# Four stages and a general path of a graph network in one block, with semaphores between the stages

## The chip, the cores and the metric

The kernel runs on one core of a Trainium2 chip. Its time is the device time of one execution in microseconds (us), and lower is better. The core's engines are TensorE (PE in the rows; PEld is its weight load), VectorE (DVE), ScalarE (ACT), GpSimd (POOL) and SyncE (SP), which here only issues transfers. A q behind a name (SPq, PEldq) is the engine's instruction queue. The engines run in parallel and wait for each other at semaphores.

## The reference

Two layers of a graph network over 100000 nodes of 128 features and 50000 edges, sorted by destination. Cut to what is computed:

```python
def gin(x, src, dst, mlp):
    agg = segment_sum(x[src], dst, num_segments=100000)
    return mlp(x + agg)

def sage(x, src, dst, W_self, W_neigh, b):
    summed = segment_sum(x[src], dst, num_segments=100000)
    deg = segment_sum(ones(src.shape[0]), dst, num_segments=100000)
    neigh = where(deg[:, None] > 0, summed / maximum(deg, 1.0)[:, None], 0.0)
    return x @ W_self + neigh @ W_neigh + b

mlp1 = lambda h: relu(h @ w1 + b1) @ w2 + b2      # 128 -> 256 -> 256
mlp2 = lambda h: relu(h @ w3 + b3) @ w4 + b4      # 256 -> 256 -> 128
h = maximum(layernorm(x), 0)
x = x + gin(relu(gin(h, src, dst, mlp1)), src, dst, mlp2)
h = maximum(layernorm(x), 0)
x = x + sage(relu(sage(h, src, dst, Ws1, Wn1, c1)), src, dst, Ws2, Wn2, c2)
```

## The kernel before

**Tiles.** The nodes go in 200 groups of 500, as 125 partitions with 4 places each. A setup works out from the sorted edges, for each group, three windows: which source row each of 125 slots fetches (`idx_all`), which node it is added to (`loc_all`) and with what weight (`wgt_all`). It also writes a verdict into the one element `whole`: 1 if all edges fit the windows, which they do here, and 0 if not.

**Stages.** Four stages, `phase1` to `phase4`, one for each half layer, run over the 200 groups. In each of them SyncE loads the group's own rows (`move`, L475, two transfers for one buffer: 112 partitions and 13) and stores results; GpSimd gathers the windows' rows with three indirect transfers (`gathers`, L463); VectorE and ScalarE prepare and split operands; TensorE transposes (L425), adds the windows by one-hot products (L434, L444) and multiplies by the weights (L393 to L395). Buffers are rings of four, so four groups' loads are under way. A stage reads what the one before it has stored in device memory (`h1_rows`, `x1_rows`, `h2_rows`), gathered rows from any group, so it can begin only when the last store has landed. Loads ahead of the first group: in the first and third stage four of about 0.25 MB; in the second and fourth four of 0.5 MB (448 + 52 KB) and four of 0.25.

**Blocks.** Each stage opens a `Block` of its own (`with ExitStack() as own`, L488, L696, L927 and L1071). At a block's end every engine drains, GpSimd collects all five and releases them. Then each engine enters the next block and asks for the verdict anew (`when`, L470): it loads `whole` from SBUF into a register and branches.

**Opening of a stage.** Buffers that TensorE transposes are 128 partitions high, and of these 125 are loaded; VectorE zeroes partitions 96 to 128 of all four first. In stages 1, 2 and 4 SyncE waits for that (`s_zero`) before it issues all loads of the first four groups at once. In stage 3 VectorE waits itself, since it writes these buffers (`hn`). In stages 3 and 4 VectorE also copies the gathers' indices, behind the memsets; in 1 and 2 GpSimd copies its own (L459).

**General path.** Behind the four stages stand 14 more blocks for the verdict 0: windows by node, four summations over edges with two blocks each, degrees, and the four stages once more. Here all are skipped: each engine that has instructions in a block loads the verdict, jumps over its part and meets the others at the barrier. TensorE has parts in eight of the 14: four short loops of `sum_over_edges` and the four stages.

## Time and profile before

| | us |
|---|---|
| median of three runs (4955.46 to 4958.76) | 4957.06 |
| the profiled execution | 4959.22 |
| its span, first to last instruction | 4957.5 |
| TensorE busy, share of the span | 4694.1, 95% |
| VectorE | 4141.3, 84% |
| GpSimd | 3272.1, 66% |
| ScalarE | 3051.2, 62% |

The mean granted clock of TensorE was 0.988 of full. A share is an average over the setup, four stages and the empty blocks, which have different limits, so the stretches have to be read apart. In the timeline's rows the first number is the start in us from the span's start, the second the time from the first to the last end of the instructions that the row merges (x4 means four of them), and the brackets hold how long the engine had been idle and what ended it; for SPq rows the second number is the time over which transfers were issued.

### The profile page before, as it was taken

The page shows a single profiled execution, that of the slowest core. Times are in us where ns is not written, and L with a number is a line of the kernel's source. Part 1 is how long each engine was busy: PE and PEld are TensorE (multiplying, and loading weights), DVE is VectorE, ACT ScalarE, POOL GpSimd, SP SyncE. Part 2 cuts the span into 40 slices and gives each one's busy share as a digit, 9 for nine tenths or more (in the row PEclk, how much of TensorE's full clock was granted, in tenths as well). Part 3 has the DMA queues.
Part 4 walks back from the last instruction along what each step waited for, and adds up shares of the span by engine and source line. Part 5 has one row for each costly group of instructions (what it writes and reads, how often), then busy time and mean ns, then how long its engine had stood idle before and what let it go on. Part 6 is the DMA issues. An engine that isn't in the chain of part 4 may idle for free. (4 is left out here: it accounts for less than half of the span.)

```text
span 4957.5 us, 114691 instructions
## 1 busy us (share of the span) xinstructions
PE 4694.1 (95%) x32062; PEld 4336.4 (87%) x32062; DVE 4141.3 (84%) x13725; ACT 3051.2 (62%) x4815; POOL 3272.1 (66%) x2849
## 2 busy tenths in 40 slices
PE   0899999999899999999999899999989999999996
PEld 0799999999888888888888899999988888888886
DVE  6899999999789999999998788888876666666664
ACT  0799999999767777777776344444434444444443
POOL 3777777777566666666664788888866666666663
PEclk9999999999999999999999899999999999999998
DMA  0455555555477777777775667666668888888884
GB/s 22 125 151 153 151 149 150 153 152 149 135 183 193 191 192 191 191 193 192 193 190 155 167 191 191 191 191 192 190 172 212 215 217 216 216 215 217 217 216 126
DMA packets 561573, 880.23 MB, mean 178 GB/s; under 512 B 265432, under 2 KB 274836, under 8 KB 561494
## 3 DMA queue, kind: packets, MB, share of 16 engines
q1 hardware_dynamic: 309902, 720.94, 51.2%
q0 software_dynamic: 250752, 158.40, 15.1%
q8 instruction: 28, 0.46, 0.0%
q14 instruction: 51, 0.42, 0.0%
q10 hardware_dynamic: 840, 0.01, 0.0%
HBM read 644.92 MB, written 308.00 MB: 192 GB/s over the span
## 5 line engine op out<-in xcount | busy, mean ns | idle before, releaser
L463 POOL DMA_INDIRECT rows<-h_rows,p4e_indices x600 | 766.4, 1277 | 442.6 <-DVE p4e_indices L1141 272.8
L463 POOL DMA_INDIRECT rows<-in_x_dram,idx_ring x600 | 826.2, 1377 | 324.1 <-POOL idx_ring L459 169.1
L463 POOL DMA_INDIRECT rows<-h_rows,idx_ring x600 | 799.7, 1333 | 324.6 <-POOL idx_ring L459 168.5
L463 POOL DMA_INDIRECT rows<-x_rows,p3e_indices x600 | 766.4, 1277 | 231.6 <-issue 162.1
L434 PE MATMUL bank<-pick,rows 125*128 125x168 f32 x4800 | 789.7, 308 | 9.2 <-DMA rows<-h_rows,p4e_indices 8.1
L411 ACT ACTIVATE act_f<-bank,b_col 128x500 f32<-128x500 f32 x800 | 537.4, 672 | 293.8 <-PE bank L395 293.8
L434 PEld LDWEIGHTS bank<-pick,rows 125*128 125x128 f32 x4800 | 698.7, 191 | 9.8 <-DMA rows<-h_rows,p4e_indices 8.5
L1156 DVE TENSOR_TENSOR tlo<-bank,thi 128x1000 fp32r<-128x1000 f32 x200 | 240.0, 1200 | 379.2 <-ACT thi L1199 379.1
L411 ACT ACTIVATE ahi<-bank,b_col 128x500 fp32r<-128x500 f32 x800 | 540.6, 676 | 0.0
L393 PE MATMUL bank<-tlo,w_hi 128*128 128x500 f32 x1200 | 507.1, 423 | 1.3 <-ACT ahi L411 1.3
L1042 ACT ACTIVATE p3e_h<-bank 125x1024 f32<-125x1024 f32 x200 | 204.9, 1025 | 475.1 <-PE bank L395 465.6
L394 PE MATMUL bank<-thi,w_lo 128*128 128x500 f32 x1200 | 468.9, 391 | 0.0
L395 PE MATMUL bank<-thi,w_hi 128*128 128x500 f32 x1200 | 468.4, 390 | 0.0
L393 PE MATMUL bank<-w_lo,ahi 128*125 128x256 f32 x1600 | 451.0, 282 | 0.0
L395 PE MATMUL bank<-w_hi,ahi 128*125 128x256 f32 x1600 | 449.4, 281 | 0.0
L394 PE MATMUL bank<-w_hi,alo 128*125 128x256 f32 x1600 | 449.1, 281 | 0.0
L1201 ACT ACTIVATE ahi<-bank 128x1000 fp32r<-128x1000 f32 x200 | 201.4, 1007 | 284.2 <-PE bank L434 284.2
L1194 ACT ACTIVATE p4e_yt<-bank,c_col 128x500 f32<-128x500 f32 x200 | 135.6, 678 | 353.8 <-PE bank L395 353.8
L643 ACT ACTIVATE p1e_x<-p1e_x,p1e_nmr,p1e_rstd 125x128 f32<-125x128 f32 x800 | 328.0, 483 | 1.1 <-DVE p1e_nmr L594 1.1
L444 PE MATMUL bank<-p2e_ones_at,p2e_rhi 125*128 125x168 f32 x1200 | 310.5, 292 | 7.1 <-DVE p2e_rlo L786 7.1
L393 PEld LDWEIGHTS bank<-w_lo,ahi 128*125 128x125 f32 x1600 | 296.7, 185 | 8.5
L394 PEld LDWEIGHTS bank<-w_hi,alo 128*125 128x125 f32 x1600 | 297.5, 186 | 0.0
(216 smaller groups left out, 14737.4 us busy)
## 6 DMA issues: line engine op xcount, KB each, us to landing
h_rows<-p1e_h SPq DMA_DIRECT2D x200, 448.0 KB
p2e_h<-h_rows SPq DMA_DIRECT2D x200, 448.0 KB
h_rows<-p3e_h SPq DMA_DIRECT2D x200, 448.0 KB
p4e_h<-h_rows SPq DMA_DIRECT2D x200, 448.0 KB
x_rows<-p2e_x SPq DMA_DIRECT2D x200, 227.5 KB
p3e_x<-x_rows SPq DMA_DIRECT2D x200, 227.5 KB
p4e_x<-x_rows SPq DMA_DIRECT2D x200, 227.5 KB
p1e_x<-in_x_dram SPq DMA_DIRECT2D x200, 224.0 KB
```

What stands on the lines that cost most here:

```text
L393: nc.tensor.matmul(out_ap, lh, rl, start=(first and n == 0), stop=False)
L394: nc.tensor.matmul(out_ap, ll, rh, start=False, stop=False)
L395: done = nc.tensor.matmul(out_ap, lh, rh, start=False, stop=(last and n == len(parts) - 1))
L411: last = nc.scalar.activation(to[q][:, b, :], psA[:, 512 * b:512 * b + GROUP], ACT.Relu, bias=bias_col[bias][:, b:b + 1])
L434: done = nc.tensor.matmul(bank[:, :, win.step * w:win.step * w + win.span], rows_q[P, w, col:col + 128], window_of(win, pick_q, w).rearran ...
L444: done = nc.tensor.matmul(bank[:, :, win.step * w:win.step * w + win.span], part[P, w, col:col + 128], window_of(win, pick_q, w).rearrange ...
L463: nc.gpsimd.indirect_dma_start(out=rows[q][P, w, 0:width], out_offset=None, in_=table, in_offset=bass.IndirectOffsetOnAxis(ap=ring[q_idx][ ...
L643: last = A(xo[r][P, j, :], xo[r][P, j, :], ACT.Relu, bias=nmr[q][P, j:j + 1], scale=rstd[q][P, j:j + 1])
L1042: A(hs[q][P].rearrange("p j f -> p (j f)"), psH[q][P], ACT.Relu).then_inc(s_hs, 1)
L1156: V.tensor_tensor(by_block(tlo[q]), by_bank(psO), by_block(thi[q]).bitcast(F32), ALU.subtract).then_inc(s_tlo, 1)
L1194: A(yt[q][:].rearrange("p j c -> p (j c)"), psY[q][:, 0:GROUP], ACT.Identity, bias=bias_col["c2"][:, 0:1]).then_inc(s_yt, 1)
L1201: A(by_block(nhi[q]), by_bank(psN), ACT.Copy).then_inc(s_nhi, 1)
```

## The change

All engines' programs now stand in one `Block` that opens ahead of the setup. At the setup's end VectorE raises `judged`, and each engine reads the verdict once, into a register that it keeps. Between two stages each engine waits for the two semaphores of the last stage's stores (`stored`). The buffers that need zeroed partitions, `hpad` (stages 2 and 4) and `xpad` (1 and 3), live throughout, and VectorE zeroes them in the setup, behind `bias_r` and ahead of its wait for `consts`. SyncE loads the first two groups' rows, waits for the first group's gathered rows (`r_in[0]`), and then issues the other opening loads. The general path has a counting semaphore (`all_through`) where it had barriers; each engine's branches over it stay.

```diff
+        hpad = [sb(f"hpad{q}", [128, PLACES, HID]) for q in range(RING)]
+        xpad = [sb(f"xpad{q}", [128, PLACES, IN_F]) for q in range(RING)]
+        def read_verdict(eng):
+            verdict_of[eng.engine] = eng.value_load(whole[0:1, 0:1], min_val=0, max_val=1)
...
+        block = graph.enter_context(nc.Block())
...
             @block.sync
             def _(sp):
...
+                sp.wait_ge(judged, 1)
+                read_verdict(sp)
...
             @block.vector
             def _(dve):
...
                 for n in bias_r:
                     V.memset(bias_r[n][:].bitcast(F32), 0.0)
+                for q in range(RING):
+                    V.memset(hpad[q][96:128], 0.0)
+                    V.memset(xpad[q][96:128], 0.0)
                 dve.wait_ge(consts, 1)
...
         def when(eng, want):
-            return eng.If(eng.value_load(whole[0:1, 0:1], min_val=0, max_val=1) == want)
+            return eng.If(verdict_of[eng.engine] == want)
+
+        def by_edge(eng, stored):
+            with when(eng, 1):
+                for s, v in stored:
+                    eng.wait_ge(s, v)
+                yield
+
+        def by_node(eng):
+            with when(eng, 0):
+                wait(eng, all_through, passed[0])
+                yield
+                eng.drain()
+                eng.sem_inc(all_through, 1)
+                left[0] += 1
+
+        def stage(eng, edges, stored):
+            return by_edge(eng, stored) if edges else by_node(eng)
...
-        def phase2(win, table, width, edges):
+        def phase2(win, table, width, edges, block, before):
...
-                ho = [st(f"{tag}h{q}", [128, PLACES, HID]) for q in range(RING)]
+                ho = hpad
...
-                block = own.enter_context(nc.Block())
                 @block.sync
                 def _(sp):
-                  with when(sp, edges):
+                  with stage(sp, edges, before):
...
-                    sp.wait_ge(s_zero, 1)
-                    for q in range(RING):
+                    for q in range(2):
+                        move(sp, ho[q], hg[q], h_in[q])
+                    sp.wait_ge(r_in[0], 16 * win.n)
+                    for q in range(2, RING):
                         move(sp, ho[q], hg[q], h_in[q])
                     for q in range(RING):
                         move(sp, xo[q], xg[q], x_in[q])
...
-                    for q in range(RING):
-                        last = V.memset(ho[q][96:128], 0.0)
-                    last.then_inc(s_zero, 1)
...
+            return [(x_out[q], MOVED * (G // 2)) for q in range(2)]
...
-        phase1(BY_EDGE, x, IN_F, 1)
-        phase2(BY_EDGE, h1_rows, HID, 1)
...
+        stored = phase1(BY_EDGE, x, IN_F, 1, block, [])
+        stored = phase2(BY_EDGE, h1_rows, HID, 1, block, stored)
+        stored = phase3(BY_EDGE, x1_rows, STATW, 1, block, stored)
+        phase4(BY_EDGE, h2_rows, HID, 1, block, stored)
```

The other stages are changed in the same way. Three places show what that does to the engines' instruction streams. First SyncE between the last store of stage one and the opening of stage two; before:

```order
L475 DMA h1_rows<-p1e_h1 13x1024
L516 UNCONDITIONAL_BRANCH [waits p1_h_out1,p1_h_out0]
L728 UNCONDITIONAL_BRANCH [waits barrier_Pool_Activation_PE_DVE_SP_release]
L470 TENSOR_LOAD whole
L470 ISA x2
L470 COMPARE_AND_BRANCH
L475 DMA p2e_h0<-h1_rows 112x1024 [waits p2_zero]
L475 DMA p2e_h0<-h1_rows 13x1024
L475 DMA p2e_h1<-h1_rows 112x1024
L475 DMA p2e_h1<-h1_rows 13x1024
L475 DMA p2e_h2<-h1_rows 112x1024
```

and after:

```order
L528 DMA h1_rows<-p1e_h1 13x1024
L502 UNCONDITIONAL_BRANCH [waits p1_h_out1,p1_h_out0]
L494 COMPARE_AND_BRANCH
L528 DMA hpad0<-h1_rows 112x1024 [waits p1_h_out1,p1_h_out0]
L528 DMA hpad0<-h1_rows 13x1024
L528 DMA hpad1<-h1_rows 112x1024
L528 DMA hpad1<-h1_rows 13x1024
L528 DMA hpad2<-h1_rows 112x1024 [waits p2_r_in0]
L528 DMA hpad2<-h1_rows 13x1024
```

The barrier, the load of `whole` and the wait for the memsets (`p2_zero`) are gone; the third buffer's load has moved behind a wait for the first gathered rows (`p2_r_in0`), and all later loads with it. Next ScalarE at the same place (`rhi` is the high part of the gathered rows, `p1e_h` the result that stage one stores); before:

```order
L652 ACTIVATE p1e_h1<-bank3 125x1024 [waits p1_h_out1,p1_H]
L633 UNCONDITIONAL_BRANCH
L855 UNCONDITIONAL_BRANCH [waits barrier_Pool_Activation_PE_DVE_SP_release]
L470 TENSOR_LOAD whole
L470 ISA x2
L470 COMPARE_AND_BRANCH
L863 ACT_TABLE_LOAD
L863 ACTIVATE p2e_rhi0<-rows0 125x768 [waits p2_r_in0]
L863 ACTIVATE p2e_rhi1<-rows1 125x768 [waits p2_r_in1]
```

and after:

```order
L703 ACTIVATE p1e_h1<-bank3 125x1024 [waits p1_h_out1,p1_H]
L502 UNCONDITIONAL_BRANCH
L494 COMPARE_AND_BRANCH
L913 ACT_TABLE_LOAD [waits p2_r_in0,p1_h_out1]
L913 ACTIVATE p2e_rhi0<-rows0 125x768 [waits p1_h_out0]
L913 ACTIVATE p2e_rhi1<-rows1 125x768 [waits p2_r_in1]
```

The load of the activation table waited for nothing, and the first conversion for `p2_r_in0`; now the table load itself carries the wait for `p2_r_in0`. Last TensorE behind the fourth stage, from its last transposes over the first two skipped parts (`se1` is a loop of the general path's summation, `p1g` its first stage); before:

```order
L1220 MATMUL bank3<-ident,p4e_yt1 125x128 x3
L1206 UNCONDITIONAL_BRANCH
L1357 UNCONDITIONAL_BRANCH [waits barrier_Pool_Activation_PE_DVE_SP_release]
L470 TENSOR_LOAD whole
L470 ISA x2
L470 COMPARE_AND_BRANCH
L1360 UNCONDITIONAL_BRANCH
L1360 ISA
L1362 MATMUL bank0<-se1_got,se1_same 125x256 [waits se_ready]
```

and after:

```order
L1268 MATMUL bank3<-ident,p4e_yt1 125x128 x3
L502 UNCONDITIONAL_BRANCH
L494 COMPARE_AND_BRANCH
L1408 UNCONDITIONAL_BRANCH [waits bn_all_through]
L1408 ISA
L1410 MATMUL bank0<-se1_got,se1_same 125x256 [waits se_ready]
L1408 REGISTER_ALU
L1408 COMPARE_AND_BRANCH
L510 UNCONDITIONAL_BRANCH
L494 COMPARE_AND_BRANCH
L449 MATMUL bank0<-ident,xpad0 128x126 [waits p1_prep,p1_own,bn_all_through]
```

A compare and branch (L494) stands ahead of each skipped part as before (L470), without the barrier and the load of the verdict between two of them; the wait for `bn_all_through` lies inside the skipped part.

## Rows read from the trace of the kernel before

**Rows 1.** Stretches: length, busy us of PE, PEld, DVE, ACT, POOL (count), clock, DMA, GB/s.
```profile
1340.00:1420.00 80.00, 55.17 (x329) 49.02 (x328) 46.17 (x128) 38.25 (x57) 46.72 (x46) 0.81 0.63 158
1420.00:2500.00 1080.00, 1080.00 (x6752) 957.34 (x6750) 1017.64 (x3379) 783.52 (x1287) 672.19 (x643) 1.00 0.74 192
3800.00:4921.00 1121.00, 1116.66 (x6749) 984.84 (x6747) 754.65 (x1669) 504.08 (x563) 703.29 (x551) 1.00 0.81 212
4921.00:4957.50 36.50, 0.33 (x4) 0.14 (x2) 0.69 (x1) 0.00 (x0) 0.00 (x0) 0.52 0.06 16
```

**Rows 2.** GpSimd at the first barrier: count, ns least/median/most, first, last start.
```profile
L488 POOLq EVENT_SEMAPHORE  x2: 17/17/17, 1350.8 to 1350.9; - x2
```

**Rows 3.** The verdict's reading on GpSimd after that barrier, same columns.
```profile
L470 POOLq TENSOR_LOAD <-whole x1: 303/303/303, 1351.0 to 1351.0; - x1
```

**Rows 4.** Timeline, first change of stage: start, us, engine, line, operation [idle before].
```profile
1351.65 1.28 ACT L863 ACT_TABLE_LOAD   x1 [4.24 <-PEq L488]
...
1353.03 1.28 POOL L463 DMA_INDIRECT rows<-h_rows,idx_ring  x1 [1.10 <-issue]
...
1355.22 0.91 DVE L847 MEMSET p2e_h<- 32x1024 f32 x1 [0.16 <-issue]
1356.16 3.82 SPq L475 DMA_DIRECT2D p2e_h<-h_rows  x8
...
1356.19 1.27 POOL L463 DMA_INDIRECT rows<-h_rows,idx_ring  x1 [0.30 <-issue]
...
1361.33 1.10 PE L425 MATMUL bank<-ident,p2e_h 126*128 126x126 f32 x4 [14.99 <-DMA p2e_h<-h_rows]
...
1364.42 0.84 ACT L863 ACTIVATE p2e_rhi<-rows 125x768 fp32r<-125x768 f32 x1 [11.49 <-DMA rows<-h_rows,idx_ring]
...
1366.44 0.51 PE L444 MATMUL bank<-p2e_ones_at,p2e_rhi 125*128 125x168 f32 x1 [4.01 <-DVE p2e_rlo L786]
```

**Rows 5.** Timeline, second change of stage.
```profile
2733.41 2.10 DVE L1022 MEMSET p3e_hn<- 32x512 f32 x4 [3.73 <-PEq L696]
...
2739.93 1.27 POOL L463 DMA_INDIRECT rows<-x_rows,p3e_indices  x1 [0.30 <-issue]
...
2743.46 0.17 DVE L992 COPY p3e_locs<-loc_all 125x3 f32<-125x3 f32 x1 [6.05 <-DMA rows<-x_rows,p3e_indices]
```

**Rows 6.** Timeline, third change of stage.
```profile
3713.29 1.27 POOL L463 DMA_INDIRECT rows<-h_rows,p4e_indices  x1 [0.30 <-issue]
...
3723.38 3.73 PE L434 MATMUL bank<-pick,rows 125*128 125x168 f32 x12 [8.07 <-DMA rows<-h_rows,p4e_indices]
...
3729.53 1.95 PE L434 MATMUL bank<-pick,rows 125*128 125x168 f32 x12 [1.11 <-DVE alo L1173]
```

**Rows 7.** Timeline of the setup.
```profile
3.60 0.27 DVE L271 MEMSET c_rows<- 128x256 f32 x1
...
6.38 6.46 DVE L273 CAST edge_f<-edge_of 100x600 f32<-100x600 int32 x1 [2.51 <-POOL ident L216]
...
8.89 3.63 POOL L221 MEMSET rows<- 128x1024 f32 x4
```

**Rows 8.** Timeline, end of the fourth stage.
```profile
4921.36 0.69 DVE L1164 TENSOR_TENSOR p4e_o<-bank,p4e_x 125x512 f32<-125x512 f32 x1 [3.50 <-PE bank L1220]
4922.09 0.76 SPq L475 DMA_DIRECT2D out_dram<-p4e_o  x2
```

**Rows 9.** TensorE's branches over the general path, five of eight, same columns.
```profile
L470 PEldq COMPARE_BRANCH  x1: 214/214/214, 4926.8 to 4926.8; - x1
...
L470 PEldq COMPARE_BRANCH  x1: 3378/3378/3378, 4930.7 to 4930.7; - x1
...
L470 PEldq COMPARE_BRANCH  x1: 4276/4276/4276, 4937.7 to 4937.7; - x1
...
L470 PEldq COMPARE_BRANCH  x1: 3528/3528/3528, 4945.6 to 4945.6; - x1
...
L470 PEldq COMPARE_BRANCH  x1: 4213/4213/4213, 4952.9 to 4952.9; - x1
```

More of the change, by code:

```diff
@@ L551, in _ @@
                 def _(dve):
-                  with when(dve, edges):
+                  with stage(dve, edges, before):
                     CH = 4
@@ L671, in _ @@
                 def _(pe):
-                  with when(pe, edges):
+                  with stage(pe, edges, before):
                     def step(k, n):
@@ L767, in _ @@
                 def _(dve):
-                  with when(dve, edges):
+                  with stage(dve, edges, before):
                     CH = 3
```

178 lines of the change are left out of this document (98 added, 80 removed).

## The prediction

> **What bounds the kernel now.** I read the table by stretches first [rows 1]. Inside the second stage TensorE is busy for the whole stretch, 1080.00 of 1080 us, and in the fourth for 1116.66 of 1121. The change touches nothing in these stretches: the loops run the same instructions on the same operands. What it can move is what lies between them: the 80 us around the first stage's end, where TensorE is busy for 55.17, the two later changes of stage, and the last 36.5 us, where TensorE works for 0.33, ScalarE and GpSimd not at all. So I then read the timeline of each change of stage, the waits at its barrier, and the branches of the tail.
>
> **A change of stage, taken apart.** At the first one GpSimd releases the barrier at 1350.9 us [rows 2]; every engine then reads the verdict from SBUF (0.303 us on GpSimd, from 1351.0 [rows 3]) and turns it into a branch; GpSimd then copies its indices, and its first gather starts at 1353.03 [rows 4]. VectorE zeroes four buffers; the fourth memset begins at 1355.22 and takes 0.91, and right behind it, at 1356.16, SyncE starts the loads. TensorE's transposes begin at 1361.33 after 14.99 us of idleness that the load of `p2e_h` ended. The products that need gathered rows begin only at 1366.44: ScalarE waited for the rows until 1364.42, VectorE made the low part, TensorE followed. So it is the gathers' landing that ends last, not the loads' beginning.
>
> **Barrier and verdict.** After the change each engine waits for the two semaphores of the last stores and goes on; the branch has its value already. From the release to GpSimd's first gather were 1353.03 − 1350.9 = 2.1 us; an index copy and its hand-over remain, about 1.0 (the idleness just ahead of the gather, which the copy precedes, is 1.10). I take 1.1 us off for every engine, between 0.3 (the verdict's reading alone) and 1.4.
>
> **Memsets.** In stages two and four SyncE waits for four memsets: 4 × 0.91 and the gaps of 0.16 make 4.3 us. With the barrier SyncE starts 1.1 + 4.3 = 5.4 us earlier. In stage two GpSimd doesn't wait for the memsets, so its gathers gain 1.1 only; in stages three and four it waits for VectorE's index copies, which stand behind the memsets. The eight memsets go into the setup, on VectorE behind `c_rows`: by size four of some 0.91 and four of some 2.10 / 4 [rows 5], about 5.8 to 6.4 us. VectorE's next instruction there, the conversion of `edge_of`, lasts 6.46 us from 6.38 and ends when GpSimd's four memsets of `rows` end (8.89 + 3.63 = 12.52) [rows 7]. The new ones would run from 3.87 to about 10.3, in front of an operation that ends at 12.8 whatever it does before: I price them at nothing. If that cover fails, all 6.4 us count. Below nothing it can't go, as work is added there. The two memsets of `b_rows` and `c_rows` took 0.27 us each beside GpSimd's work. The Trainium skill, SBUF — State Buffer, section "SBUF: two separate sides", says that VectorE in some modes and GpSimd hold a shared port in turns, each blocking the other for a whole instruction; the conversion's 6.46 us looks like that, while the two short memsets show none of it. By that rule the setup could end 6.4 us later; it is a rival below.
>
> **First stage.** It loses the setup's barrier and verdict, 1.1 us at most for GpSimd's chain; its loads no longer wait for memsets, but its gathers set its start. I take −1, between 0 and −1.4.
>
> **Second stage.** Gathers start 1.1 us earlier. The third was issued at 1356.19, which took 1.27, so until near 1357.5, and its rows were there at 1364.42, 6.9 us later. At the third stage's start the same distance was 2.3 us: the third gather at 2739.93 + 1.27 = 2741.20, and VectorE's wait ended at 2743.46 [rows 5]. The difference is what SyncE has queued: 3 MB (four loads of 0.5 MB and four of 0.25) against 1 MB (four of 0.25). The change lets only two loads of `hpad` (1 MB) go ahead of the first gathers and holds the rest until these have landed. So the rows should land at 1356.4 + 2.3 = 1358.7, 5.7 us earlier. Against this stands a wait that the order shows: ScalarE's table load, 1.28 us, ran hidden at 1351.65 [rows 4], and now stands behind the wait for the first rows, so the conversion starts 1.28 us after they land. 5.7 − 1.3 = 4.4. The later groups' loads now meet the second group's gathers, so not less than 1.1 and not more than 5.7 is to be had: I take **−4.4**.
>
> **Third stage.** VectorE's four memsets (2.10 us) and the barrier go: 2.1 + 1.1 = 3.2 for the index copies and for the gathers that wait for them (TensorE's first products wait for these through VectorE). Splitting its loads buys little, since rows landed 2.3 us after issue already. The late table load falls on the first group alone, whose next step waits for VectorE anyway. **−3.3**, between −2.1 and −4.
>
> **Fourth stage.** Memsets and barrier hold up the index copies and so the gathers: −5.4. The third gather was issued at 3713.29, so by 3714.56, and TensorE's products began at 3723.38, 8.8 us later [rows 6]. With 1 MB ahead instead of 3 that distance should fall to about 2.3: 3709.2 + 2.3 = 3711.5, or −11.9. The second group's products can't follow at that distance, because 2 MB of held loads are then under way with its rows; they began at 3729.53, and its gathers gain 5.4 at least. Between −5.4 and −11.9 I take **−9**, near the middle, since the two groups pull to either end and the steps behind run at TensorE's pace. The table load here stands behind the transposes, which have several us to spare.
>
> **Tail.** The last output is written by VectorE at 4921.36 and its stores go out at 4922.09 [rows 8]; the span ends at 4957.5. What lies between are fourteen empty blocks of the general path. TensorE stands in eight of them and jumps over its part in each [rows 9]: four short branches of 0.21 to 0.24 us over the loops that sum edges, and four long ones, 3.378 + 4.276 + 3.528 + 4.213 = 15.4 us, over whole stages. The rest of the 36 us is barriers, loads of the verdict, and waiting for the slowest engine at each block. After the change the branches remain, one for each place, but no engine waits for another. TensorE, done at about 4921.3, needs 15.4 + 4 × 0.23 and some 1.5 for what lies between and for the block's one barrier: 4939. So −18.5. The bounds: −3 if each long one doubles, −33 if they cost as little as the short ones. The Trainium skill says in Runtime: NRT & Kernel Launch, section "Instruction fetch mechanics", that a taken branch out of the fetched window waits for a transfer; the four long rows agree with it. Advanced Engine Details and Errata, section "Control Flow Timing", puts a compare-and-branch at 108 ns; by that figure eight take 0.9 us and the tail would save some 33, which the long rows speak against.
>
> **The sum.** −1 − 4.4 − 3.3 − 9 − 18.5 = −36.2 us. The profiled execution took 4959.22 us, 1.7 more than its span of 4957.5, so it would take 4923.0. It lies 2.2 above the median of the three runs, 4957.06; against that median the forecast is 4920.9, so **4921**. A measurement here can tell about 0.2% (9.9 us) from no change.
>
> **Rivals.**
> 1. The starts gain only what their own head start gives: 0, −1.1, −2.1 and −5.4, as the held loads collide with the second group's rows and the table load eats the rest. With the tail that is −27: 4930. For it: rows that took 8.8 us to land beside 3 MB. Against: 2.3 us beside 1 MB. 0.17.
> 2. The skips are cheap once no verdict and barrier stands between them: the tail saves up to 33 instead of 18.5, giving 4957.06 − 36.2 − 14.5 = 4906. For it: the four short branches of the same form. Against: the four long ones [rows 9], one at each jump over a stage. 0.12.
> 3. The setup's memsets and GpSimd's block each other, as the rule on the shared port has it: +6.4, 4927. 0.05.
> 4. The tail gets worse where it was to get better: fetches of five engines fall together and each long skip doubles to about 8 us; the tail saves 3 and all is −21: 4936. 0.04.
> 5. It does not do what it says: the stores' landing, not the barrier, holds every start, and the engines spend in the skips what they spent in barriers. Less than 9.9 us in all: 4947 to 4957. 0.05. Against: GpSimd stands at the barrier and the rest only 2.1 us before its gather, but the memsets alone are 4.3 us of the fourth stage's start, and TensorE's long branches cover 15.4 of the tail's 36.
> 6. **Slower.** A cost in every step: buffers that live throughout lie elsewhere in SBUF and TensorE's transposes or VectorE's operations on them take longer. To end 9.9 us above, this must give back 36.2 + 9.9 = 46 us, over 800 steps (4 stages of 200 groups) 58 ns each, about 1% of a step (4957.5 / 800 = 6.2 us). Above that it decides, since TensorE has no slack to take it [rows 1]. No row shows an instruction whose time depends on its buffer's place. 0.03; it gives 4967 and more.
>
> **How the numbers follow.** The forecast's chance is 0.54, with its own range of 4912 to 4928. From 4905 to 4935 the range takes in rivals 1, 2 and 3 and leaves out 4, 5 and 6, together 0.12, and some of the forecast's own far ends. Faster by over 0.2%: the forecast and rivals 1 to 4, 0.92. Within: 0.05. Slower: 0.03.
>
> **What would show it.** In the trace after: eight memsets in setup and an unchanged end of the conversion near 12.8; the first gather of stage two some 2 us behind the landing of the last stores; its rows landing some 2.3 us after the third issue, and the table load between them and the first conversion; TensorE's first products of stage four 9 to 12 us nearer to the last stores; four long branches of TensorE close together in a tail of some 18 us. I am wrong if the steps in the middle of a stage have another length, if the first rows still take 7 to 9 us to land, or if the long branches shrink or grow.

## The result, and the profile after

The changed kernel takes 4924.92 us (median of four executions, 4924.21 to 4925.7) where the kernel before takes 4956.26 (four, 4954.85 to 4958.76): a ratio of 0.9936, with a 95% interval of 0.9919 to 0.9953, or 31.3 us less. The forecast was 4921, in a range of 4905 to 4935. The two profiled executions lie 33.5 us apart (4959.22 and 4925.7, spans 4957.5 and 4924.0), so the sum can be checked term by term. A stage's end is here the end of the last instruction that writes its output: ScalarE's last `p1e_h`, VectorE's last reciprocal into `p2e_x`, ScalarE's last `p3e_h`, VectorE's last `p4e_o`. In the kernel before these are at 1347.40, 2729.68, 3700.22 and 4922.06; after the change:

```profile
1344.06 1.02 ACT L703 ACTIVATE p1e_h<-bank 125x1024 f32<-125x1024 f32 x1 [3.72 <-PE bank L419]
...
2724.11 0.18 DVE L898 RECIPROCAL p2e_x<-p2e_dev 125x4 f32<-125x4 f32 x1 [0.36 <-ACT p2e_dev L934]
...
3689.65 1.02 ACT L1091 ACTIVATE p3e_h<-bank 125x1024 f32<-125x1024 f32 x1 [2.28 <-PE bank L419]
...
4905.34 0.69 DVE L1215 TENSOR_TENSOR p4e_o<-bank,p4e_x 125x512 f32<-125x512 f32 x1 [3.51 <-PE bank L1268]
```

| us | before | after | measured | forecast |
|---|---|---|---|---|
| setup and stage one, to its end | 1347.40 | 1345.09 | −2.3 | −1 |
| stage two, end to end | 1382.3 | 1379.2 | −3.1 | −4.4 |
| stage three | 970.5 | 966.4 | −4.2 | −3.3 |
| stage four | 1221.8 | 1215.4 | −6.5 | −9 |
| tail, to the end of the span | 35.4 | 18.0 | −17.5 | −18.5 |

**Setup.** The timeline after shows the eight memsets between 4.12 and 10.42 and, behind them, the rows that answer to [rows 7]:

```profile
8.89 3.63 POOL L236 MEMSET rows<- 128x1024 f32 x4
8.97 0.91 DVE L292 MEMSET hpad<- 32x1024 f32 x1 [0.16 <-issue]
...
10.43 2.41 DVE L295 CAST edge_f<-edge_of 100x600 f32<-100x600 int32 x1
```

The conversion starts 4.05 us later and ends at 12.84 as it did; the memsets cost nothing. They kept their own 0.91 us beside GpSimd's memsets, so rival 3 is out.

**First change of stage** (timeline after, answering to [rows 4]):

```profile
1348.59 10.09 SPq L528 DMA_DIRECT2D hpad<-h_rows  x8
...
1349.55 1.28 POOL L487 DMA_INDIRECT rows<-h_rows,idx_ring  x1 [0.95 <-POOL idx_ring L483]
...
1352.71 1.27 POOL L487 DMA_INDIRECT rows<-h_rows,idx_ring  x1 [0.30 <-issue]
...
1357.17 1.28 ACT L913 ACT_TABLE_LOAD   x1 [12.08 <-DMA rows<-h_rows,idx_ring]
...
1360.49 0.51 PE L468 MATMUL bank<-p2e_ones_at,p2e_rhi 125*128 125x168 f32 x1 [6.59 <-DVE p2e_rlo L839]
...
1368.39 0.51 PE L468 MATMUL bank<-p2e_ones_at,p2e_rhi 125*128 125x168 f32 x1 [3.43 <-DVE p2e_rlo L839]
```

Counted from the end of stage one, the first gather is 1.2 us earlier than before and SyncE's first load 5.3. ScalarE waits for the first rows until 1357.17, 3.2 us after the third gather's issue ended at 1353.98, and then the table load stands open for its 1.28 us. TensorE's first products come 3.6 us earlier than before, counted so; the second group's then wait again.

**Second change of stage** (timeline after, answering to [rows 5]):

```profile
2730.99 1.27 POOL L487 DMA_INDIRECT rows<-x_rows,p3e_indices  x1 [0.30 <-issue]
...
2734.55 0.17 DVE L1045 COPY p3e_locs<-loc_all 125x3 f32<-125x3 f32 x1 [3.52 <-DMA rows<-x_rows,p3e_indices]
...
2739.55 1.28 ACT L1095 ACT_TABLE_LOAD   x1 [15.48 <-PE bank L458]
```

Counted from the end of stage two, the third gather and the landing of the first rows are both 3.5 us earlier than before, and 2.3 us apart as there. ScalarE loads its table only behind TensorE's first sum, and VectorE waits 3.70 us for the second group's rows (until 2741.28), where it waited 2.38 before.

**Third change of stage** (timeline after, answering to [rows 6]; below it, from the kernel before, the third group's products):

```profile
3698.21 1.27 POOL L487 DMA_INDIRECT rows<-h_rows,p4e_indices  x1 [0.30 <-issue]
...
3702.66 3.73 PE L458 MATMUL bank<-pick,rows 125*128 125x168 f32 x12 [1.99 <-DMA rows<-h_rows,p4e_indices]
...
3711.76 3.65 PE L458 MATMUL bank<-pick,rows 125*128 125x168 f32 x12 [3.69 <-DMA rows<-h_rows,p4e_indices]
...
3719.43 1.88 PE L458 MATMUL bank<-pick,rows 125*128 125x168 f32 x12
```

```profile
3735.49 1.88 PE L434 MATMUL bank<-pick,rows 125*128 125x168 f32 x12
```

From the end of stage three, the first group's products are 11.2 us earlier than before, the second's 8.2, the third's 6.5, and the stage's end 6.5. So the first group's gain is near the prediction's far end, and 4.7 us of it are handed back within two groups. Of these, 3.0 are the second group's wait for its gathered rows. The other 1.7 are TensorE's clock. Behind that wait it runs the second group's products at half its clock (1.2 of 2.4 GHz), in 3.65 us instead of the 1.95 of [rows 6]; the third group's products wait for nothing. In two stretches after the change (length, busy us of PE, PEld, DVE, ACT, POOL, granted clock, DMA share, GB/s):

```profile
3708.50:3711.90 3.40, 0.14 (x1) 0.14 (x2) 2.49 (x8) 0.61 (x1) 2.79 (x3) 1.00 1.09 231
3711.90:3715.30 3.40, 3.40 (x13) 3.40 (x14) 0.00 (x0) 0.00 (x0) 2.75 (x3) 0.50 1.10 232
```

**Tail.** TensorE's branches over the general path, in pairs of a short and a long one ([rows 9]; count, ns least, median, most):

```profile
L494 PEldq COMPARE_BRANCH  x2: 210/1804/3397, 4904.6 to 4904.9; - x2
...
L494 PEldq COMPARE_BRANCH  x2: 228/2741/5254, 4908.3 to 4908.6; - x2
...
L494 PEldq COMPARE_BRANCH  x2: 237/2284/4331, 4913.9 to 4914.2; - x2
...
L494 PEldq COMPARE_BRANCH  x2: 232/2437/4642, 4918.6 to 4919.0; - x2
```

They follow one another directly and end at 4923.6, 0.4 before the span. The four long ones take 17.6 us together, where they took 15.4.

### The profile page after: what moved, and what is told of

Same layout as the page of the kernel before. It is cut to its first block, busy times and chain, and to the rows that moved or that the text cites. A ratio compares the mean times of both kernels' runs of the same rounds, so it can differ in the third digit from the quotient of the medians.

```text
span 4924.0 us, 114319 instructions
## 1 busy us (share of the span) xinstructions
PE 4694.4 (95%) x32062; PEld 4339.1 (88%) x32062; DVE 4131.8 (84%) x13717; ACT 3049.2 (62%) x4815; POOL 3274.6 (67%) x2849
## 3 DMA queue, kind: packets, MB, share of 16 engines
q0 software_dynamic: 250752, 158.40, 15.4%
## 4 chain that ended last, share of the span: by engine, by line
PE 88%; POOL 3%; DMA 3%; issue 3%; DVE 2%; ACT 0%; POOLq 0%; DVEq 0%; SPq 0%
PE bank L417 17%; PE bank L419 17%; PE bank L418 17%; PE bank L458 13%; PE bank L449 10%; PE bank L468 5%; PE bank L441 3%; PE bank L1268 3%; POOL rows L487 3%; DMA rows<-x_rows,p3e_indices 2%; PE bank L959 2%; DVE pick L1056 0%; POOL swin L244 0%; DVE rows L1052 0%; DMA rows<-h_rows,p4e_indices 0%
## 5 line engine op out<-in xcount | busy, mean ns | idle before, releaser
L449 PE MATMUL bank<-ident,hpad 126*128 126x126 f32 x3200 | 447.4, 273 | 17.9 <-DMA hpad<-h_rows 17.9
L449 PEld LDWEIGHTS bank<-ident,hpad 126*128 126x128 f32 x3200 | 370.4, 141 | 68.5 <-issue 18.3
L694 ACT ACTIVATE xpad<-xpad,p1e_nmr,p1e_rstd 125x128 f32<-125x128 f32 x800 | 328.3, 483 | 1.1 <-DVE p1e_nmr L648 1.1
```

Of the source, the lines that this page charges most:

```text
L449: done = nc.tensor.matmul(ps[:, 512 * b + COLS * j:512 * b + COLS * j + SUB + 1], at(j), ident[0:SUB + 1, 0:SUB + 1], start=(j == 0), stop ...
L694: last = A(xo[r][P, j, :], xo[r][P, j, :], ACT.Relu, bias=nmr[q][P, j:j + 1], scale=rstd[q][P, j:j + 1])
```

## The experiments

The theory after this reading: an opening is bound by transfers, so what counts is when the first of them starts (the head start), and not in which order they go; and the tail is one engine's chain of far jumps. The rival is the prediction's own step: the split brings 3.3 us more at the second stage and 3.6 at the fourth, and the memsets cost the second stage nothing.

**The loads unsplit.**

```diff
-                    for q in range(2):
+                    for q in range(RING):
                         move(sp, ho[q], hg[q], h_in[q])
-                    sp.wait_ge(r_in[0], 16 * win.n)
-                    for q in range(2, RING):
-                        move(sp, ho[q], hg[q], h_in[q])
```

> The changed kernel with one part undone: SyncE issues all opening loads of a stage at once, without the wait for the first gathered rows. By the prediction's step the split is worth about 3.3 us at the second stage and 3.6 at the fourth beyond the head start (4.4 against 1.1, 9 against 5.4), so the run would take about 7 us more, 4932. The rival, formed from the changed kernel's trace: holding the loads moves the queue from the first group's rows (landed 3.1 us after their issue) to the second's and third's (8.7 and 9.8 us after theirs in the fourth stage), so the steps that follow gain next to nothing. By it TensorE's first products come some 5 us later in stages two and four, the third group's in the fourth stage at most 1 us later, and the run takes 0 to 3 us more, 4925 to 4928.

4926.80 us, 1.9 more than the changed kernel and not the 7 of the prediction's step, which falls. In the timeline of this kernel stage four's first products come late and the third group's do not (stage three ended at 3691.16):

```profile
3708.76 3.73 PE L458 MATMUL bank<-pick,rows 125*128 125x168 f32 x12 [7.75 <-DMA rows<-h_rows,p4e_indices]
3714.91 1.95 PE L458 MATMUL bank<-pick,rows 125*128 125x168 f32 x12 [0.76 <-DVE alo L1212]
3720.89 1.88 PE L458 MATMUL bank<-pick,rows 125*128 125x168 f32 x12
```

Counted from the end of stage three, that is 5.6 us later for the first group than with the split, 2.7 for the second and 1.0 for the third. The stage's length is 1215.35 against 1215.36, but that is a coincidence: the 1.0 us came back as some 5 ns a step, and behind the opening of this stage two executions of one kernel (the zeroing alone, below) differ by 1.5 us. Over all four stages the split is worth 1.0 us by the lengths and nothing at the openings (tables below).

**The memsets back at each stage's start**, loads split, no barriers.

```diff
-                    V.memset(hpad[q][96:128], 0.0)
-                    V.memset(xpad[q][96:128], 0.0)
...
+                    for q in range(RING):
+                        last = V.memset(ho[q][96:128], 0.0)
+                    last.then_inc(s_zero, 1)
...
+                    sp.wait_ge(s_zero, 1)
                     for q in range(2):
```

> The changed kernel with the memsets back at the start of each stage, where SyncE (stages one, two and four) or VectorE (three) waits for them; the loads stay split, the barriers stay away. By the prediction: nothing for stage two (its gathers don't wait for memsets, and the two loads have time), 2.1 us for stage three, 4.3 for stage four, up to 1 for stage one: 6.4 to 8 us, about 4932. Rival one: all four count in full, 2.1 + 4.3 + 2.1 + 4.3 = 12.8 us, 4938. Rival two: the second and third group's rows end last in stage four whatever its first gathers do, so that its 4.3 is mostly absorbed: 2 to 4 us, 4928.

4943.77 us, 18.9 more, above every expectation. The stages are 0.8, 6.6, 2.0 and 5.0 us longer, and the tail 3.5. Stage two is the surprise. Its timeline:

```profile
1353.57 1.27 POOL L484 DMA_INDIRECT rows<-h_rows,idx_ring  x1 [0.30 <-issue]
1353.61 9.28 SPq L525 DMA_DIRECT2D hpad<-h_rows  x8
...
1361.37 1.28 ACT L922 ACT_TABLE_LOAD   x1 [15.43 <-DMA rows<-h_rows,idx_ring]
```

SyncE's two loads begin together with the third gather, and its rows take until 1361.37, 6.5 us after their issue ended at 1354.84, instead of 3.2. What is held behind them comes later still: the fourth group's rows land 35.6 us after the stage's start, where in the changed kernel they were there within 29.6 and no one waited.

```profile
1381.55 0.84 ACT L922 ACTIVATE p2e_rhi<-rows 125x768 fp32r<-125x768 f32 x1 [5.56 <-DMA rows<-h_rows,idx_ring]
```

TensorE goes on 5.8 us later than in the changed kernel, and at half its clock until 1388.7 (products of 0.62 us instead of 0.39), so that the stage's first output comes 7.6 us later, 1.9 of it by the clock. The memsets did cost stage two, through the loads and not through the gathers' issue. The 3.5 us in the tail are not the memsets' own time: there VectorE makes six slow jumps (2.4 to 4.7 us each) instead of four, as in the run with the semaphores alone further down.

**The verdict read at each stage and part again.**

```diff
-            return eng.If(verdict_of[eng.engine] == want)
+            return eng.If(eng.value_load(whole[0:1, 0:1], min_val=0, max_val=1) == want)
```

> The changed kernel with one part undone: every engine reads the verdict from SBUF anew at each stage and at each part of the general path, instead of once. A reading with its register work takes 0.6 to 0.7 us. By the theory that the tail is one engine's chain of branches, TensorE's eight readings add 8 x 0.6 = 4.9 us to the tail, and the three changes of stage some 0.6 each where the reading stands in front of the wait for the stores and is therefore hidden, thus 0 to 2: about 4930 to 4932. The rival, that readings run ahead of the branches' fetches and are hidden in them: within 1 us of the changed kernel, 4925.

4931.60 us, 6.7 more, as expected in size but spread otherwise: stage two 2.1 longer, stage three 1.1, the tail 2.7. In stage two SyncE's reading isn't hidden, because it comes behind its own wait for the last stores: its first load starts 4.3 us after the end of stage one instead of 3.5, and ScalarE's wait for the rows ends 13.02 us after it instead of 12.08. In the tail the eight readings should have added 4.9, but TensorE's long branches are shorter with readings between them (row of the last three; the four are 3.9, 3.8, 3.7 and 3.7):

```profile
L494 PEldq COMPARE_BRANCH  x3: 236/3650/3720, 4920.4 to 4925.8; - x3
```

15.1 us instead of 17.6. That fits engines that hinder each other when they all jump at once, which no run here separates further.

This run also tells the clock from the rows in stage four, because there the clock stayed up. The second and third group's products (stage three ended at 3694.22):

```profile
3713.88 1.98 PE L458 MATMUL bank<-pick,rows 125*128 125x168 f32 x12 [1.85 <-DMA rows<-h_rows,p4e_indices]
...
3721.59 1.98 PE L458 MATMUL bank<-pick,rows 125*128 125x168 f32 x12 [1.55 <-DMA rows<-h_rows,p4e_indices]
```

The second group's take 1.98 us and not 3.65, but now the third group's wait for their rows too (1.55 us), and then the fourth's (0.58), and the stage is only 0.5 us shorter (1214.9). So in this run late rows alone hand back most of what the first group gained.

**One jump.** All functions of the general path are kept until the end and emitted behind a single branch for each engine:

```diff
         def by_node(eng):
-            with when(eng, 0):
-                wait(eng, all_through, passed[0])
-                yield
+            wait(eng, all_through, passed[0])
+            yield
...
+        for n, parts in block.parts.items():
+            @getattr(edges_block, n)
+            def _(eng):
+                with when(eng, 0):
+                    for before, part in parts:
+                        passed[0] = before
+                        part(eng)
```

> The changed kernel with one branch for each engine over the whole general path, instead of one over each of its parts. By the theory that TensorE's four long branches (3.4, 5.3, 4.3 and 4.6 us) are one far jump each and follow one another, one far jump remains: the tail from the last output's end to the end of the span falls from 18.7 us by 12 to 13, and the run takes about 4912. The last stores' landing some 3.1 us behind the last output is the floor. Rival one: the cost goes with the distance jumped over, and one jump over everything costs as much as the four: 4924 to 4926. Rival two: another engine's fetches then end last, VectorE's four gaps of 3 to 5 us with them: only some 3 us gained, 4922.

4913.44 us (four executions, 4911.02 to 4915.64), a ratio of 0.9914 to the kernel before (0.9898 to 0.9931). TensorE's and SyncE's branches at its end:

```profile
L494 PEldq COMPARE_BRANCH  x1: 3707/3707/3707, 4901.6 to 4901.6; - x1
...
L494 SPq COMPARE_BRANCH  x1: 45/45/45, 4906.3 to 4906.3; - x1
```

One far jump of TensorE is left, 3.7 us over everything, within the range of the four in the changed kernel (3.4 to 5.3); the tail falls from 18.0 to 6.2 us. What ends it now is SyncE, which waits for the last stores until 4906.1 and then jumps. So the jumps' cost goes with their number. With them fall the transfers that the trace lists as instructions (queue: packets, MB, share of 16 engines), from 24 in the changed kernel's tail (4904 to 4924, first two rows) to 7 here (4901 to 4909.2); the kernel before had 32 (last two, 4922 to 4957.5):

```profile
q8 instruction: 7, 0.11, 3.5%
q14 instruction: 17, 0.14, 3.4%
...
q8 instruction: 2, 0.03, 2.0%
q14 instruction: 5, 0.04, 1.5%
...
q14 instruction: 25, 0.20, 2.0%
q8 instruction: 7, 0.11, 1.6%
```

**The held loads spread out** in stages two and four (the fourth group's rows and half of x behind the second group's gathers, the other x behind the third's).

```diff
-                    for q in range(2, RING):
-                        move(sp, ho[q], hg[q], h_in[q])
-                    for q in range(RING):
-                        move(sp, xo[q], xg[q], x_in[q])
+                    move(sp, ho[2], hg[2], h_in[2])
+                    sp.wait_ge(r_in[1], 16 * win.n)
+                    move(sp, ho[3], hg[3], h_in[3])
+                    for q in range(2):
+                        move(sp, xo[q], xg[q], x_in[q])
+                    sp.wait_ge(r_in[2], 16 * win.n)
+                    for q in range(2, RING):
+                        move(sp, xo[q], xg[q], x_in[q])
```

> The changed kernel with the held loads of stages two and four spread out: the third group's rows behind the first group's gathers as now, the fourth's and two groups' x behind the second group's gathers, the other x behind the third's. By the theory that the held loads queue ahead of the second and third group's gathered rows (landed 3711.7 and 3717.5 in the fourth stage), these land earlier, the third group's products begin near 3716 instead of 3719.4, and stages two and four together gain 3 to 5 us: 4920 to 4922. The rival: the same bytes are needed within the same few groups, so the queue only moves on once more: within 1 us of the changed kernel, 4924 to 4926.

4931.49 us, 6.6 more: both expectations missed. Stage four is 1.2 us shorter, as the theory has it in sign, but stage two 4.5 longer, and stage three, which this edit leaves alone, 1.8. In stage two the first group's rows land hardly earlier (11.8 us after the stage's start instead of 12.1), the second's 4.0 us (ScalarE waits for them until 1362.80), and the price comes later: until 1381.77 TensorE waits 7.8 us for a chain that begins with the fourth group's rows, landing at 1378.51.

```profile
1378.51 0.84 ACT L917 ACTIVATE p2e_rhi<-rows 125x768 fp32r<-125x768 f32 x1 [6.84 <-DMA rows<-h_rows,idx_ring]
...
1381.77 0.76 PE L417 MATMUL bank<-tlo,w_hi 128*128 128x500 f32 x1 [7.78 <-ACT ahi L435]
```

While it stands idle its granted clock falls to half, and there it stays until 1386.6; the products take 0.62 us instead of 0.39 (columns as in the third change of stage):

```profile
1376.40:1381.70 5.30, 0.00 (x0) 0.00 (x0) 0.04 (x1) 3.19 (x6) 3.92 (x4) 0.50 0.94 217
1381.70:1386.60 4.90, 4.83 (x12) 3.92 (x13) 4.00 (x9) 1.67 (x2) 3.48 (x4) 0.50 0.30 69
```

The stage's first output comes 5.4 us later than in the changed kernel, 3.2 by the wait and 2.2 by the clock.

**The table load drawn ahead** by a dummy operation on ScalarE before the wait for the stores.

```diff
             with when(eng, 1):
+                if stored and eng.engine == nc.scalar.engine:
+                    nc.scalar.activation(warm[:], eps_col[:], ACT.Copy)
                 for s, v in stored:
```

> The changed kernel with one dummy operation on ScalarE ahead of each stage's wait for the stores, which draws the load of the activation table to that place. In the changed kernel it stands open in stage two: 1.28 us between the landing of the first gathered rows at 1357.1 and the first conversion. By the theory that the second group's rows (landed 1366.3) end later than this anyway, TensorE's first products of stage two come 1.3 us earlier and the stage's end not: 4924 to 4925. The rival, by the prediction's step, which subtracted the table load from the gain of stage two: 1.3 us less in all, and up to 1.3 more in stage three, 4922 to 4923.5.

4923.64 us in a single execution, 1.3 less than the changed kernel's median, which says nothing: the kernel before took 2.1 more in this comparison than in the first one (4958.4 and 4956.3). The load runs at 1344.93, the first conversion of stage two begins with its rows at 1356.80, and TensorE's first products come at 1358.82, 1.5 us earlier counted from the stage's start; but the second group's wait again, and by the stage's first statistics (`p2e_stats`, 1386.52 against 1386.17) nothing is left. Stage two's end is still 3.7 us nearer, of which 1.6 is the clock (last section) and the rest a shorter pace in its middle, which this edit doesn't explain. Stage two's opening behaves as the theory says; in stage three the first output comes 1.4 us earlier than in the changed kernel. What one execution gains on top stays open.

**The zeroing alone**, put into the kernel before: `hpad` and `xpad` live throughout and are zeroed in the setup, all else is as it was.

```diff
+                for q in range(RING):
+                    V.memset(hpad[q][96:128], 0.0)
+                    V.memset(xpad[q][96:128], 0.0)
...
-                    sp.wait_ge(s_zero, 1)
                     for q in range(RING):
```

> The kernel before with one part of the change alone: the padded buffers live throughout and are zeroed in the setup, so no load waits for a memset; barriers, readings of the verdict, the unsplit loads and the tail stay. From the run with the memsets back (0.9, 6.6, 2.0 and 5.0 us in the four stages) the rival expects the whole 14.5 us: 4942. The theory expects less in stage two, since unsplit loads that start 4.3 us earlier then stand ahead of all the first gathers: 0.5 + 3 + 2.1 + 4.3 = 10, so 4947. By the prediction's step, by which the memsets cost stage two nothing, 0.5 + 0 + 2.1 + 4.3 = 7: 4950.

4957.63 us, no gain. Stages two to four were 2.5, 1.9 and 4.2 us shorter, but stage one 6.5 longer, by single groups, here the one between 570.60 and 579.31 (ScalarE's outputs of stage one; the steps are 5.9 to 6.1 otherwise):

```profile
570.60 1.01 ACT L653 ACTIVATE p1e_h<-bank 125x1024 f32<-125x1024 f32 x1
579.31 1.00 ACT L653 ACTIVATE p1e_h<-bank 125x1024 f32<-125x1024 f32 x1
```

In that step one gather takes 2.30 us to issue, and VectorE then waits for its rows:

```profile
571.02 2.30 POOL L468 DMA_INDIRECT rows<-in_x_dram,idx_ring  x1 [0.30 <-issue]
...
577.00 0.68 DVE L570 BATCH_NORM_STATS2 p1e_stats<-rows 125x6 f32<-125x128 f32 x3 [2.85 <-DMA rows<-in_x_dram,idx_ring]
```

Each of the four steps of 7 us or more has a gather issue of 2.15 to 2.30 us in front of it; in the changed kernel no issue in this stretch (200 to 1340 us) takes over 1.77. So the same kernel was timed again.

> The same kernel as in the run e7 (the kernel before with the zeroing alone moved to the setup), timed. In e7 stages two to four were 2.5, 1.9 and 4.2 us shorter than before, and stage one 6.5 longer, by single groups of 7 to 8.7 us among those of 5.96. If that was a disturbance of one execution, the median lies 8 to 11 us below the kernel before, 4947 to 4949. The rival, that buffers which live throughout lengthen stage one itself: every execution is slow, 4955 to 4958.

4949.14 us, the median of ten executions from 4947.36 to 4962.0 (one at 4962.0, the others up to 4952.25), a ratio of 0.9985 (0.9975 to 0.9994) to a kernel before of 4958.48 in that comparison. The disturbance of stage one belongs to single executions, and the zeroing alone is worth 9.3 us by the medians, between 3 and 12 by the interval. Of the sums expected of it this rules out 14.5, but it can't tell the theory's 10 from the 7 of the prediction's step: unsplit, the memsets cost stage two 0.5 to 2.0 us at its opening (second table below).

**One jump, spread loads and early table together.**

> One jump for each engine over the general path, the held loads spread out and the early table load together. If each does what its own run is expected to do by the theory (about 11.5 measured for the one jump, 3 to 5 for the loads, 0 for the table), about 4909; if only the one jump counts, 4913.

4918.89 us, in four executions from 4912.69 to 4925.60. The profiled one had the disturbed stage one too (1230.9 us, with nine gather issues of over 2 us, most of them 120 us apart), and a stage two of 1383.2, with the half clock and the late first output (5.4 us) of the spread run. The sum of the parts doesn't appear.

**The semaphores alone**: the memsets back at each stage's start and the loads unsplit, in the changed kernel (both edits above).

> The changed kernel with both the memsets back at each stage's start and the loads unsplit: what is left of the change is the one block, the semaphores in place of the barriers, and the verdict read once. By the theory each opening gains 1.1 us (p1 1, p2 1.1, p3 1.1, p4 1.1) and the tail 14 to 17.5: 4936 to 4940, with stage two 1 us shorter than before (1381) where it was 3.6 longer with the memsets back and the loads split (1385.8). The rival, that the memsets in front cost 6.6 us in stage two whatever the loads do: stage two 1385, 4942 to 4945.

4939.47 us, within the theory's range. Stage two has the length it had in the kernel before, 1382.4, or 1380.8 without the clock's 1.6 (last section), and not the 1385.8 of the split loads behind memsets. The rival falls: a split whose first loads start late is worse than none.

**The best of it**: one jump, early table, loads spread in stage four only.

> One jump for each engine over the general path, the early table load, and the held loads spread out in stage four alone (its own run with both stages spread made stage four 1.2 us shorter and stage two 4.5 longer). If these add up to the one jump's 4913.4: 4910 to 4912. The rival, that stage four's pace and not its opening decides what is left: 4913 and above.

4913.13 us (four executions, 4910.0 to 4914.3), 0.9908 of the kernel before (0.9891 to 0.9925), not to be told from the one jump alone. Stage four shows why. Its third products come 4.6 us earlier than in the changed kernel, and then VectorE's outputs stall:

```profile
3721.81 0.68 DVE L1220 TENSOR_TENSOR p4e_o<-bank,p4e_x 125x512 f32<-125x512 f32 x1
...
3732.27 0.69 DVE L1220 TENSOR_TENSOR p4e_o<-bank,p4e_x 125x512 f32<-125x512 f32 x1 [4.48 <-DMA out_dram<-p4e_o]
```

10.5 us between two outputs that lie 5.9 apart in the changed kernel; the stage ends up 0.4 shorter, all of it pace (from the fifth output on it is 0.8 later), and 1.0 longer than with the one jump alone. What the order of the transfers gives to the first groups, the next ones give back.

The lengths, worked out for every run from the ends named above, in us (one profiled execution each). Two executions of one kernel, the zeroing alone, differ by 1.5 us in the openings of stages two and three, and by as much behind the openings of stages three and four, so that differences of this size between two rows say nothing:

| kernel | one | two | three | four | tail |
|---|---|---|---|---|---|
| before | 1222.9 | 1382.3 | 970.5 | 1221.8 | 35.4 |
| zeroing alone | 1220.8 | 1381.0 | 968.7 | 1216.4 | 35.6 |
| semaphores alone | 1221.4 | 1382.4 | 968.4 | 1220.4 | 20.8 |
| semaphores and split | 1221.5 | 1385.8 | 968.4 | 1220.3 | 21.5 |
| semaphores and zeroing | 1220.5 | 1380.8 | 966.0 | 1215.4 | 18.6 |
| all three (the change) | 1220.7 | 1379.2 | 966.4 | 1215.4 | 18.0 |
| and one jump | 1220.4 | 1378.9 | 965.9 | 1213.9 | 6.2 |

The openings by themselves, as the time to the sixth output of each stage, counted from the end of the stage before (in stage one from the setup's end), in us against the kernel before:

| kernel | one | two | three | four | sum |
|---|---|---|---|---|---|
| zeroing alone | −1.2 | −0.5 | −2.8 | −4.5 | −9.0 |
| the same, first execution | −1.2 | −2.0 | −1.3 | −4.8 | −9.2 |
| semaphores alone | −0.6 | −0.8 | −0.1 | −1.5 | −3.0 |
| semaphores and split | −0.5 | +4.2 | +0.1 | −1.5 | +2.3 |
| semaphores and zeroing | −1.5 | −2.3 | −3.4 | −5.5 | −12.7 |
| all three (the change) | −1.3 | −3.4 | −1.3 | −6.5 | −12.4 |

So the zeroing is worth 9 us, the semaphores 3, and the split on top nothing in sum: 1 us gained in each of stages two and four, 2 lost in stage three, in part within what two executions differ by. What the lengths have beyond this, 3.6 us, comes behind the openings.

## Why the prediction was right, and where not

The direction and the size held: the tail is over half of the gain, and of the openings stage four's is the largest. Stages two and three changed places. That the sum came as near as 33.5 us by the profiles, where 36.2 was forecast, is in part luck: stages one and three gave 2.2 more than forecast, not by the path described, and made up for some of the 4.8 by which stages two and four and the tail fell short. Point by point:

- **Barrier and verdict**, 1.1 us for an opening: the first gather came 1.2 earlier in stage two. The run with the semaphores alone gains 1.5, 2.2 and 1.5 in the lengths of stages one, three and four, and 1.5 in stage two with the clock's 1.6 set aside; at the openings themselves 0.6, 0.8, 0.1 and 1.5. Right in size over the four, not stage by stage.
- **Setup**: the cover named for the memsets held to the hundredth of a microsecond. By the Trainium skill, SBUF — State Buffer, section "SBUF: two separate sides", a VectorE instruction in some modes is blocked by GpSimd; the trace fits this for the conversion (2.41 us here, 6.46 before, ending 0.3 us behind GpSimd's memsets both times) and shows none of it for VectorE's memsets.
- **Stage one**, −1 forecast, −2.3 measured. 1.2 lies in the opening (first output 36.94 us after the setup's last instruction instead of 38.12); 1.1 comes as 5 ns in each of the 200 steps. In all six kernels of the table with the new buffers the stage is 1183.7 to 1183.9 us long behind its first output, in the kernel before 1184.8. No run here tells where these come from, and the forecast has no term for them.
- **Stage two**, −4.4 forecast, −3.1 measured, −4.7 without the clock; of this −3.4 lies in the opening and the rest is some 6 ns a step. Its working was wrong twice all the same. That the memsets cost stage two nothing isn't so where the loads are split: they hold the first two, which then collide with the gathers (6.6 us). With unsplit loads it is nearly so (1.6 us of length between the two kernels with semaphores, 0.5 to 2.0 at the opening between those with barriers). And "rows land 2.3 us after the third issue" was 3.2. The exposed table load was right for the first group, and didn't matter at the second.
- **Stage three**, −3.3 forecast, −4.2 measured. The gathers and their landing came 3.5 earlier, 2.3 us behind the third issue as before. But the table load was not hidden in another wait: TensorE's first sum was ready, and ScalarE loaded its table from 2739.55 to 2740.83; and VectorE waited longer than before for the second group's rows. So the first output came only 1.3 earlier, where it came another 1.4 earlier with the table load drawn ahead and 2.1 with the loads unsplit. The other 2.9 us came later in the stage, whose steps are uneven (4.5 to 5.6 us). That isn't the path of the forecast, and no run shows its cause.
- **Stage four**, −9 forecast, −6.5 measured. This is the mis-sized term. Its far end was right for the first group's products, −11.9 forecast and −11.2 measured. The step that was off is "near the middle, since the two groups pull to either end". The second group's products came 8.2 earlier, but ran at half the clock, which cost 1.7 us; and in the run where the clock stayed up the third and fourth group waited for their rows instead. Beyond the head start the forecast has 3.6 us for the split, and 1.0 came of it at the opening. The zeroing alone gives 4.5 us there (5.4 by the length) and the semaphores alone 1.5, with the split's 1.0 some 7 where the change has 6.5.
- **Tail**, −18.5 forecast, −17.5 measured, as one chain of TensorE's jumps. They took 17.6 us instead of 15.4: they grew, one of the prediction's signs of being wrong, by 2.2 us in all. The runs with one jump (6.2 us) and with readings between the jumps (15.1 for the four) bear the mechanism out. Seven of the instruction transfers took 3.5% of 16 engines over 20 us, some 11 us in sum, where they took 1.6% over 35.5, some 9 (the q8 rows above). An estimate from these two shares is 2 us more, as much as the long branches grew, which fits engines that hinder each other and doesn't show it. The Trainium skill's Runtime: NRT & Kernel Launch, section "Instruction fetch mechanics", has a taken branch out of the fetched window wait for a transfer; all runs agree, at 3.3 to 5.6 us for TensorE's jumps over a stage. The 108 ns that the Trainium skill's Advanced Engine Details and Errata, section "Control Flow Timing", gives for a compare-and-branch don't hold for them.

Of the rivals, the first (starts that gain only their head start) came nearest to the truth for the split, but had 0 and −1.1 for stages one and two, where the openings gave −1.3 and −3.4. No per-step cost appeared, and the steps in the middle of stage four are the same to 0.02 us over 200 groups.

## What to carry to other kernels

At the start of a stage that is bound by transfers, let the first transfer start as early as the data allow: move the preparation away, replace the barrier by the one semaphore that matters. Reordering the transfers among themselves moves the wait to a later step: giving way to the first gathers was worth nothing in sum here, and cost stage two 5.0 us at its opening when the loads ahead of them had started late. Read the granted clock beside each wait, because an engine that has stood idle can run its next products at half of it. A path that is never taken still costs: put one branch in front of all of it, since in this kernel the price went with the number of far jumps (17.6 us for four, 3.7 for one) and not with the distance.

## What was unexpected in the hardware

TensorE's granted clock fell not only in openings, but also once at the end of stage two, where the pipeline drains: to half, 1.2 of 2.4 GHz, from 2708.4 to 2711.8. In the changed kernel, and in the one jump's below it (the same columns):

```profile
2708.40:2711.80 3.40, 3.40 (x11) 2.88 (x12) 2.61 (x13) 0.00 (x0) 0.00 (x0) 0.50 0.25 77
2705.00:2710.00 5.00, 3.16 (x14) 2.39 (x12) 2.76 (x4) 3.13 (x6) 0.00 (x0) 0.84 0.08 21
2710.00:2715.00 5.00, 4.61 (x17) 3.43 (x15) 1.69 (x11) 1.72 (x4) 0.00 (x0) 0.82 0.10 33
```

```profile
2705.00:2710.00 5.00, 3.16 (x16) 2.40 (x15) 3.16 (x7) 3.13 (x6) 0.00 (x0) 1.00 0.00 0
2710.00:2715.00 5.00, 3.59 (x16) 2.63 (x14) 2.16 (x12) 2.74 (x6) 0.00 (x0) 1.00 0.17 54
```

Over the first 5 us the engine was busy for 3.16 in both kernels, with one idle stretch of 1.84 us in each, so these rows don't tell why it fell in one and not in the other. The last groups' steps were 7.07 and 7.80 us instead of 6.64 and 6.64, so it cost 1.6 us. The profiled executions of the unsplit and the semaphores-alone kernels show the same loss (8.20, and 6.78 and 8.08), and so do that of the spread loads (8.21) and the first execution of the zeroing alone (7.05 and 7.86); those of the other kernels in the table do not.

Which jumps are slow changes with the program's length: VectorE made four slow ones of ten in the changed kernel and six of ten with the memsets back (with the loads split or not), and there it, and not TensorE, ended the span (3.5 us more). And stage one, in some executions and in kernels that are fast in others, loses 8 to 10 us by single steps of 7 to 8.7 us among those of 5.96. In the two traces that have them, each comes behind a gather that took 2.15 to 2.30 us to issue; what lengthens the issue stays open.
